# A Runge-Kutta loop of 512 steps: loops of single steps, shared right-hand sides, and side sums on GpSimd

**Profiler page.** One profiled execution on the slowest core, in us unless ns is written; L12 is line 12 of the kernel. 1 busy time (PEld: TensorE's weight loads), 2 busy tenths in 40 slices (PEclk: granted clock), 3 DMA queues, 4 the chain that ended last, 5 costly groups with the idle time before them and its releaser, 6 DMA issues.

```text
span 7579.7 us, 721114 instructions
## 1 busy us (share of the span) xinstructions
PE 6901.3 (91%) x328265; PEld 6471.1 (85%) x328265; DVE 6229.3 (82%) x38002; ACT 1440.8 (19%) x6924; POOL 0.7 (0%) x6
## 2 busy tenths in 40 slices
PE   8999989899898998989989899898998989999999
PEld 7888888888888888888888888888888888888888
DVE  7888878788787888878888788787887878888888
ACT  1111111111111111111111111111111111111111
POOL 0000000000000000000000000000000000000000
PEclk9999999999999999999999999999999999999999
DMA  1000000000000000000000000000000000000000
GB/s 39 1 9 9 0 9 9 9 9 0 9 9 9 9 0 9 9 9 9 0 9 9 9 9 0 9 9 9 9 0 9 9 9 9 0 9 9 6 6 6
DMA packets 15201, 57.68 MB, mean 8 GB/s; under 512 B 1680, under 2 KB 1688, under 8 KB 15008
## 3 DMA queue, kind: packets, MB, share of 16 engines
q1 hardware_dynamic: 15008, 54.57, 2.8%
HBM read 37.79 MB, written 16.78 MB: 7 GB/s over the span
## 4 chain that ended last, share of the span: by engine, by line
PE 45%; DVE 38%; issue 12%; ACT 3%; DVEq 2%; DMA 0%; SPq 0%; ACTq 0%
PE lanes L202 29%; PE lanes L211 14%; DVE turned L406 4%; DVE act_words L366 3%; ACT act_words L309 3%; DVE current L412 3%; DVE known L396 3%; DVE p L439 2%; DVE cubic L389 2%; DVE base L401 2%; DVE m L435 2%; DVE dq L431 2%; DVE act_words L372 2%; DVE p_open L556 1%; DVE m_all L554 1%
## 5 line engine op out<-in xcount | busy, mean ns | idle before, releaser
L202 PE MATMUL lanes<-whole,act_words 128*8 128x128 f32 x131072 | 4395.1, 274 | 471.9 <-ACT act_words L309 386.4
L202 PEld LDWEIGHTS lanes<-whole,act_words 128*8 128x8 f32 x131072 | 3237.5, 90 | 888.0 <-ACT act_words L309 762.9
L211 PE MATMUL lanes<-parts,act_words 128*24 128x128 bf16 x196608 | 3543.4, 220 | 122.9 <-issue 122.5
L211 PEld LDWEIGHTS lanes<-parts,act_words 128*24 128x24 bf16 x196608 | 3230.2, 93 | 127.7 <-issue 123.3
L309 ACT ACTIVATE act_words<-Q 128x32 f32<-128x32 f32 x3072 | 704.8, 229 | 4521.9 <-DVE Q L425 4521.8
L406 DVE STREAM_TRANSPOSE turned<-lanes 128x128 f32<-128x128 f32 x4096 | 1275.8, 311 | 325.5 <-PE lanes L202 140.5
L366 DVE TENSOR_TENSOR act_words<-act_words 128x32 f32<-128x32 f32 x4098 | 774.0, 189 | 347.4 <-ACT act_words L309 302.1
L372 DVE TENSOR_TENSOR act_words<-act_words 128x32 f32<-128x32 f32 x4098 | 690.1, 168 | 17.5
L435 DVE SCALAR_TENSOR_TENSOR m<-p,Q 128x64 f32<-128x64 f32 x2048 | 433.0, 211 | 265.4 <-issue 262.4
L389 DVE SCALAR_TENSOR_TENSOR cubic<-square,Q 128x64 f32<-128x64 f32 x2048 | 459.0, 224 | 104.7
L412 DVE TENSOR_REDUCE current<-turned 128x32 f32<-128x96 f32 x2048 | 542.2, 265 | 0.0
(11 more groups left out here) (52 smaller groups left out, 1762.8 us busy)
## 6 DMA issues: line engine op xcount, KB each, us to landing
x_in<-in_x SPq DMA_DIRECT2D x32, 512.0 KB, 6.3
x_out<-in_x SPq DMA_DIRECT2D x32, 512.0 KB, 4.9
out<-x_out SPq DMA_DIRECT2D x32, 512.0 KB, 4.2
coupling_rows<-in_L_cond_coupling SPq DMA_DIRECT2D x8, 512.0 KB, 7.0
cond_rows<-in_cond SPq DMA_DIRECT2D x1, 32.0 KB
bias_rows<-in_L_cond_bias SPq DMA_DIRECT2D x1, 4.0 KB
```

The source lines that it names most:

```text
L202: mm = eng.matmul(lanes[0][j * LANES:j * LANES + B, :], act_words[s % 2][:, k, 0, :], whole[:, k, j, :, :].rearrange("p c i -> p (c i)"), ...
L211: mm = eng.matmul(lanes[1][j * LANES:j * LANES + PARTS * B, :], held, parts[w][:, k, j, :, :].rearrange("p c i -> p (c i)"), start=(k, w) ...
```

**Timings so far.**

| what | value |
|---|---|
| time, median of 3 | 7574.52 us (7570.08 to 7576.83) |
| the profiled execution's own time | 7581.57 us |
| its span in the profile | 7579.7 us |
| TensorE matmuls busy | 6901.3 us (91%) |
| TensorE weight loads busy | 6471.1 us (85%) |
| VectorE busy | 6229.3 us (82%) |
| ScalarE busy | 1440.8 us (19%) |
| GpSimd busy | 0.7 us (0%) |
| mean granted TensorE clock | 0.988 |

**Computes.**

```python
def _derivative(q, p, drive, coupling, bias):
    i_couple = jnp.tanh(q) @ coupling.T
    dq = q - q ** 3 / 3.0 - p + drive + i_couple + bias
    dp = EPSILON * (q + ALPHA - BETA * p)
    return (dq, dp)

def _rk4_step(q, p, drive, coupling, bias):
    dq1, dp1 = _derivative(q, p, drive, coupling, bias)
    dq2, dp2 = _derivative(q + 0.5 * DT * dq1, p + 0.5 * DT * dp1, drive, coupling, bias)
    dq3, dp3 = _derivative(q + 0.5 * DT * dq2, p + 0.5 * DT * dp2, drive, coupling, bias)
    dq4, dp4 = _derivative(q + DT * dq3, p + DT * dp3, drive, coupling, bias)
    q_next = q + DT / 6.0 * (dq1 + 2 * dq2 + 2 * dq3 + dq4)
    p_next = p + DT / 6.0 * (dp1 + 2 * dp2 + 2 * dp3 + dp4)
    return (jnp.clip(q_next, -CLAMP, CLAMP), jnp.clip(p_next, -CLAMP, CLAMP))

# q = p = cond_2048 at the start; drive of step t is x[:, t, :]; x is (8, 512, 1024), all float32
# output: x + (q after each step)
```

**Change tried.**

- The blocks are gone. TensorE, ScalarE and VectorE each have one loop over all 512 steps, one step per iteration; GpSimd has a loop over rounds of 8 steps, written out.
- x, the condition, the matrix and the bias are laid out by the host in the kernel's own order (the output is laid back likewise), so that no transposes are left. x comes in pieces of four steps, which are read both as the drive and for the output.
- GpSimd makes `forced` (x plus bias), `force` (less p), the differences of q, `m_mid`, `last_force`, and the output's sum: seven 128x64 operations per step.
- VectorE has per stage end `cubic`, then `base = cubic * const + ends`. `less_p`, `known` and `dq` are gone, and the step's end comes from differences of q. The words of the high group's tanh for stage 0 are made at the head of the next iteration, no longer ahead of the loop's branch.
- The matrix's bf16 words are made from rows loaded in order, on ScalarE and VectorE.
- The matmuls and their order in a stage are as before.

```diff
-        def for_blocks(eng, run):
-            run(0, 0, True, False)
-            run(1, 1, True, False)
-            with eng.Fori(1, BLOCKS // 2 - 1) as pair:
-                run(pair * 2, 0, True, True, pair)
-                run(pair * 2 + 1, 1, True, True, pair)
-            run(BLOCKS - 2, 0, True, True)
-            run(BLOCKS - 1, 1, False, True)
-        def count_step(eng, b, t):
-            return eng.snap(b * STEPS + (t + 1))
...
+            def load(h, k):
+                eng.dma_start(x_in[:, h * SOME:(h + 1) * SOME, :, :], x[k]).then_inc(x_loaded[h], 16)
+            def store(h, k):
+                eng.dma_start(out[k], x_out[:, h * SOME:(h + 1) * SOME, :, :]).then_inc(stored[h], 16)
+            eng.dma_start(Q[0][:, :, :], cond).then_inc(cond_loaded, 16)
+            for k in range(CH):
+                eng.dma_start(whole[:, k, :, :, :], coupling[:, k, 0, :, :, :]).then_inc(coupling_loaded, 16)
+                eng.dma_start(rows[:, k, :], coupling[:, k, 1, :, :, :].rearrange("m j c i -> m (j c i)"))\
+                   .then_inc(rows_loaded, 16)
+            eng.dma_start(bias_col[:, :], bias).then_inc(bias_loaded, 16)
+            for h in range(2):
+                load(h, h)
+            with eng.Fori(0, ROUNDS - 1) as r:
+                for h in range(2):
+                    eng.wait_ge(out_made, eng.snap(r * ROUND + ((h + 1) * SOME + 1)))
+                    store(h, eng.snap(r * 2 + h))
+                    load(h, eng.snap(r * 2 + (h + 2)))
+            for h in range(2):
+                eng.wait_ge(out_made, T - ROUND + (h + 1) * SOME + 1)
+                store(h, 2 * (ROUNDS - 1) + h)
+            for h in range(2):
+                eng.wait_ge(stored[h], 16 * (ROUNDS + 1))
...
-                if has_next:
-                    turn_drive(b + 1, 1 - slot, pair + slot)
-                if has_done:
-                    turn_trace(b - 2, slot)
-                with eng.Fori(0, STEPS) as t:
-                    step = count_step(eng, b, t)
-                    for s in range(STAGES):
...
+            with eng.Fori(0, T) as t:
+                step = eng.snap(t + 1)
+                for s in range(STAGES):
+                    eng.wait_ge(act_ready[0][s], step)
+                    for k in range(PER):
...
+            with eng.Fori(0, T) as t:
+                step = eng.snap(t + 1)
+                clips = eng.snap(step + 1)
+                for s in range(STAGES):
+                    after = (s + 1) % STAGES
+                    made = U if s == 3 else Q[s + 1]
+                    for g in range(G):
+                        eng.wait_ge(q_ready[g][s], step)
+                        eng.activation(of_group(act_words[after % 2], g)[:, :, 0, :], of_group(made, g), ACT.Tanh)\
+                           .then_inc(act_ready[g][after], 1)
+                    if s == 3:
+                        eng.wait_ge(q_clipped, clips)
+                    eng.activation(square[after][:, :, :], Q[after][:, :, :], ACT.Square)\
+                       .then_inc(square_ready[after], 1)
...
+            def count(value):
+                return value if isinstance(value, int) else eng.snap(value)
+            def make_forced(t):
+                eng.tensor_tensor(forced[:, :, :], x_in[:, t, :, :], bias_wide[:, :, :], ALU.add)\
+                   .then_inc(forced_ready, 1)
+            def make_force(step):
+                eng.wait_ge(forced_ready, step)
+                eng.wait_ge(p0_ready, step)
+                eng.tensor_tensor(force[:, :, :], forced[:, :, :], p0[:, :, :], ALU.subtract)\
+                   .then_inc(force_ready, 1)
+            def add_x(t):
+                eng.tensor_tensor(x_out[:, t, :, :], Q[0][:, :, :], x_in[:, t, :, :], ALU.add)\
+                   .then_inc(out_made, 1)
+            eng.wait_ge(bias_widened, 1)
+            eng.sem_inc(out_made, 1)
+            for h in range(2):
+                eng.sem_inc(stored[h], 16)
+            eng.wait_ge(x_loaded[0], 16)
+            make_forced(0)
+            make_force(1)
+            def take_round(r, last):
+                for t in range(ROUND):
+                    step = count(r * ROUND + (t + 1))
+                    for g in range(G):
+                        eng.wait_ge(q_ready[g][0], step)
+                    eng.tensor_tensor(gain_one[:, :, :], Q[1][:, :, :], Q[0][:, :, :], ALU.subtract)\
+                       .then_inc(gain_one_ready, 1)
+                    for g in range(G):
+                        eng.wait_ge(q_ready[g][1], step)
+                    eng.tensor_tensor(gain_two[:, :, :], Q[2][:, :, :], Q[0][:, :, :], ALU.subtract)\
+                       .then_inc(gain_two_ready, 1)
+                    eng.wait_ge(m3_ready, step)
+                    eng.tensor_tensor(m_mid[:, :, :], m2[:, :, :], m3[:, :, :], ALU.add).then_inc(m_mid_ready, 1)
+                    eng.wait_ge(p4_ready, step)
+                    eng.tensor_tensor(last_force[:, :, :], forced[:, :, :], p4[:, :, :], ALU.subtract)\
+                       .then_inc(last_force_ready, 1)
+                    next_step = count(r * ROUND + (t + 2))
+                    if not (last and t == ROUND - 1):
+                        after = (t + 1) % ROUND
+                        if after % SOME == 0:
+                            eng.wait_ge(x_loaded[after // SOME], count(r * 16 + (16 if after else 32)))
+                        eng.wait_ge(last_force_ready, step)
+                        make_forced(after)
+                        make_force(next_step)
+                    if t % SOME == 0:
+                        eng.wait_ge(stored[t // SOME], count(r * 16 + 16))
+                    eng.wait_ge(q_clipped, next_step)
+                    add_x(t)
+            with eng.Fori(0, ROUNDS - 1) as r:
+                take_round(r, False)
+            take_round(ROUNDS - 1, True)
...
+            for k in range(CH):
+                eng.wait_ge(rows_loaded, 16 * CH)
+                eng.tensor_tensor(left[:, k, :], rows[:, k, :], upper(rows[:, k, :]), ALU.subtract)\
+                   .then_inc(left_made, 1)
+                eng.wait_ge(left_made, k + 1)
+                eng.tensor_tensor(parts[2][:, k, :, :, :].rearrange("p j c i -> p (j c i)"), left[:, k, :],
+                                  upper(left[:, k, :]), ALU.subtract).then_inc(parts_made, 1)
...
-            def make_known(s, step):
-                eng.wait_ge(less_p_ready[s], step)
+            def make_base(s, step):
                 eng.wait_ge(cubic_ready[s], step)
-                eng.scalar_tensor_tensor(known[s][:, :, :], cubic[s][:, :, :], -1.0 / 3.0, less_p[s][:, :, :],
-                                         ALU.mult, ALU.add).then_inc(known_ready[s], 1)
-            def make_base(s, of, step):
-                eng.scalar_tensor_tensor(base[s][:, :, :], of[:, :, :], AHEAD[s], Q[0][:, :, :],
+                eng.wait_ge(ends_ready[s], step)
+                eng.scalar_tensor_tensor(base[s][:, :, :], cubic[s][:, :, :], -AHEAD[s] / 3.0, ends[s][:, :, :],
                                          ALU.mult, ALU.add).then_inc(base_ready[s], 1)
+            def make_end(end, of, far, near, ready):
+                eng.scalar_tensor_tensor(end[:, :, :], of[:, :, :], far, near[:, :, :],
+                                         ALU.mult, ALU.add).then_inc(ready, 1)
...
-                    eng.wait_ge(p0_ready, step)
-                    eng.wait_ge(q_clipped, step)
-                    eng.wait_ge(drive_ready, drives)
-                    make_m(m0, p0, Q[0], m0_ready)
-                    eng.tensor_tensor(less_p[0][:, :, :],
-                                      drive[slot][:, bass.ds(t, 1), :, :].rearrange("p o c b -> p (o c) b"),
-                                      p0[:, :, :], ALU.subtract).then_inc(less_p_ready[0], 1)
-                    make_cubic(0, step)
-                    make_known(0, step)
-                    eng.wait_ge(m0_ready, step)
-                    step_less_p(1, m0, K)
-                    eng.wait_ge(known_ready[0], step)
-                    make_base(0, known[0], step)
...
-                    make_dq(2, step)
-                    eng.wait_ge(m_mid_ready, step)
-                    eng.scalar_tensor_tensor(m_most[:, :, :], m_mid[:, :, :], 2.0, m0[:, :, :],
-                                             ALU.mult, ALU.add).then_inc(m_most_ready, 1)
-                    eng.wait_ge(dq_ready[2], dqs)
-                    eng.wait_ge(dq_two_ready, step)
-                    eng.scalar_tensor_tensor(dq_three[:, :, :], dq[2][:, :, :], 2.0, dq_two[:, :, :],
-                                             ALU.mult, ALU.add).then_inc(dq_three_ready, 1)
-                    make_cubic(3, step)
-                    make_rest(1, 3, step)
-                    make_known(3, step)
-                    make_last(1, 3, step)
-                    eng.wait_ge(dq_three_ready, step)
-                    eng.wait_ge(known_ready[3], step)
```

(161 more changed lines are left out.)

289 lines of the change are left out of this document (46 added, 243 removed).

**Predicted.** The prediction took a ring through TensorE and VectorE to bound the kernel. Its sum was 512 x 13.45 + 45 = 6931 us, plus 15 us for GpSimd and VectorE interfering: 6946 us, 6860 to 7090 in 8 of 10 cases.

**After the run.** Change in run time: -11.0%.

The changed kernel takes 6737.15 us (median of 4 runs, 6736.18 to 6737.83) against 7573.25 us of the kernel before on the same chip: a ratio of 0.8896, 95% interval 0.888 to 0.8911. The forecast was 6946 us with a range of 6860 to 7090 us. The direction held; the gain was a third larger than forecast.

What follows compares the result with a forecast made beforehand.

Steps and rivals of the forecast that it cites:

- the step shrinks by 0.65 us at its head: First stage of a step: VectorE turns the low lanes near 3003.25, not 3003.89; step from 14.10 to about 13.45 us.
- the blocks' 10 us each go: Block changes: 235.7 us per block against 225.6 us of steps; one loop pays once, about 310 of 320 us go.
- the start stays: Start of the kernel: stays near 45 us; transposes go, but the same matrix is loaded and split.
- the allowance for GpSimd: Added to the sum: 15 us for GpSimd and VectorE in each other's way.
- VectorE is back near 3002.4: Step's head: VectorE goes round the loop's branch right after the clip, which ends at 3001.82, and is back near 3002.4.
- six sums of about 0.13 us each: VectorE behind the branch: rest, cubic, end, last, base and m0 remain before the turn, about 0.13 us each.
- sums saved there lie in slack: Last three stages, 9.78 us together: sums moved to GpSimd or dropped lie beside a nearly full TensorE.
- the forecast's way to slower: GpSimd's seven sums take over 1 us each or hold VectorE up; steps gain 1.5 us, some 7700 us; slower 0.03.

**Why the gain was larger than forecast.**

The forecast was 6946 us, within 6860 to 7090; measured were 6737 us. It had three terms: the step shrinks by 0.65 us at its head (333 us), the blocks' 10 us each go (310 us), and the start stays.

**What the measured 836 us are.** The main cause is that VectorE no longer holds TensorE up at the head of each step: a step within a block took 14.10 us and takes 13.09, about 520 us in all. The second is that there are no blocks any more: about 300 us, from their transposes and long adds and from loops entered anew. The start gives 19 us. Undone one after another, each run against the next, the parts are:

| from | to | us | what it is |
|---|---|---|---|
| 7574.5, kernel before | 7392.9, no transposes, x laid out by the host, old sums, two inner loops of 16 steps | 182 | about 130 at the blocks (transposes, long adds, TensorE's clock, see below), 33 in the steps (14.10 to 14.04 us; the handling of the drive is the likely cause, not shown), 18 at the start (first low `U` at 44.0 instead of 62.5 us) |
| 7392.9 | 7162.1, the same in one loop of 512 steps | 231 | about 171 for the entries into inner loops, 62 in the steps (14.04 to 13.91 us) |
| 7162.1 | 6871.8, new list of sums, five of them on GpSimd | 290 | a shorter list ahead of the turn |
| 6871.8 | 6737.2, the high words behind the branch | 135 | the branch runs beside the tanh |

**The head of the step was the right place, and its size was off.** The forecast took the first of the four stages from 4.32 to 3.67 us; it fell to 3.33, so that 512 steps gave 0.34 x 512 = 174 us more. That is most of the miss of 209 us; the other three stages gave some 15 us, and the start and the allowance for GpSimd the rest. The step of the forecast that failed is "VectorE is back near 3002.4", that is 0.57 us after the end of the clip, the last instruction ahead of the loop's branch. That number was the issue gap of the old kernel, and it was carried over to another loop and another order of work. In the changed kernel the next instruction starts 0.24 us after the end of the clip (3003.50 to 3003.74). The profile puts this idle time down to the tanh, but the tanh ends at 3003.53, so hardly any of it is a wait for it. With the old sums in the single loop the gap was 0.34 us, and in two inner loops 0.46 us, with the same list of sums; with the new list and the high group's words ahead of the branch again it was 0.25 us and the time 6871.8 us. So the gap is no constant of a branch: it depended on the form of the loop, and on which instruction stands behind the branch. Why it does was not shown.

The forecast's other number there, six sums of about 0.13 us each, was right: the sixth starts 0.72 us after the first (3003.74 to 3004.46). VectorE could then have started the turn near 3004.60 (an estimate, from the 0.14 us between two of its sums); it starts it at 3004.71, because TensorE's lanes are done only at 3004.64. So the head gained all that it could, up to TensorE: the turn came 1.21 us after the clip's end (3003.50 to 3004.71) where the forecast had 1.43 us.

A smaller part of the same term: the clip itself starts 1.57 us after the low `U` (3001.73 to 3003.30), where it took 1.70 us (2999.92 to 3001.62). The new order makes `m_all` ahead of `U`, and the low words start at 3002.22, 0.03 us after the tanh has ended; with the old list in the single loop they start later and the clip is at 1.70 us again. 0.22 and 0.13 us together are the 0.34 us, but for rounding.

**The other three stages.** The forecast said that sums saved there lie in slack, beside TensorE. They do: 9.75 us against 9.78. With `force`, both differences, `m_mid` and `last_force` back on VectorE the kernel took 6795.4 us, only 58 us more for 2560 sums of 0.22 us each. So in the changed kernel GpSimd's five sums are worth 58 us, and the greater part of the 290 us in the table's third row is a shorter list; what GpSimd was worth with the high words still ahead of the branch was not run.

**The blocks.** The forecast said 10 us per block beyond its steps, 310 us in all, from transposes, long adds and whatever a newly entered loop costs. The size was right (about 300 us), but it had not said which of these it is. Somewhat more than half is the newly entered loop: with the old sums in inner loops of 16 steps and no transposes the surplus was 5.5 us per entry, of 9.7 us in the kernel before. The other 4.2 us are what the transposes, the long adds and the lower clock make together; they were not taken apart.

What makes an entry dear was shown with the changed kernel's own steps. Run in inner loops of 16, two copies of the code in turn and no transposes, they took 6981.3 us, 244 us more, and the instruction queue moved 190 packets (3.11 MB) instead of 5 (0.08 MB), six packets of 16 KB per entry, while TensorE's weight loads stood idle for up to 1.35 us at a time on issue. With one copy of the code under the same nesting there were 5 packets and 6778.5 us. So some 203 us, 6.5 us per entry, come with instructions loaded anew. Of the other 41 us some 26 are a step longer by 0.05 us throughout, and 12 the entries, 0.4 us each. The granted clock was 0.996 with two copies and 1.000 with one, so a small part of the 203 us may be the clock's.

The Trainium skill (Runtime: NRT & Kernel Launch, section Instruction fetch mechanics) says that instructions are fetched in blocks of 16 KiB, that TensorE holds 2048 of them, and that a branch to what isn't held waits for a fetch. By that page one step fits (327680 matmuls and as many weight loads over 512 steps are 1280 instructions) and two copies, 2560, do not; the packets and the two times here agree. The same section also calls what is held a window of two such blocks; a loop of 1280 instructions would then be fetched anew in every step, and the 5 packets of the whole run speak against that. It says too that kernels prefer full unrolling because of branches; here a rolled loop of one step was the fastest form tried, with next to no issue time (28.0 and 2.8 us of the weight loads' idle time in the whole run). Full unrolling was not tried.

**GpSimd in VectorE's way.** The 15 us allowed for it were not seen as a loss, and the forecast's way to slower, sums of over 1 us on GpSimd, did not come: they took 0.32 to 0.40 us. VectorE's split of the high tanh does grow when it meets a sum of GpSimd:

```profile
3006.64 0.37 POOL L281 TENSOR_TENSOR gain_one<-Q 128x64 f32<-128x64 f32 x1 [2.75 <-DVE Q L381]
...
3006.80 0.26 DVE L334 TENSOR_TENSOR act_words<-act_words 128x32 f32<-128x32 f32 x1
...
3007.96 0.32 DVE L362 STREAM_TRANSPOSE turned<-lanes 128x128 f32<-128x128 f32 x1 [0.37 <-PE lanes L175]
```

The split takes 0.26 us (timeline of the changed kernel), and 0.18 us in the kernel that had this sum on VectorE. But VectorE waits 0.37 us for TensorE afterwards, so it costs nothing. The Trainium skill (SBUF — State Buffer, section SBUF: two separate sides) says that VectorE's operations with two inputs and GpSimd's exclude one another on a shared pair of ports; the trace agrees that both meet, while an overlap of 0.21 us (3006.80 to 3007.01) made the operation longer by 0.08 us only, so it was not shut out for the whole of it.

**The start.** The forecast left it at 45 us; the span less 512 steps of 13.09 us is 33 us. The first low `U` comes at 43.4 instead of 62.5 us.

**What to carry to other kernels.**

When an engine's loop contains a branch, put behind it the work whose input comes late from another engine, so that the branch runs while that input is made; and measure the gap at a branch in the loop in question, since it was 0.24 to 0.57 us for one and the same engine. A loop within a loop also cost in every step here, 0.05 us with the short list of sums and 0.12 us with the long one, not only where it is entered. Read the instruction queue's line on the page: packets in the hundreds say that code is loaded again and again; then try one loop with one copy of its body, small enough to be held, before blocks with work of their own in between. Before sums are moved to another engine, look for the stages in which the engine waits anyway: there they are free on either.

**What was not expected of the hardware.**

- Entering a second copy of a loop body of 1280 TensorE instructions cost about 6.5 us more than entering the same copy again (203 us over 31 entries), in the first pass after the entry, with idle gaps of 0.7 to 1.35 us of the weight loads in the middle of runs of matmuls. Entering the same copy again cost 0.4 us.
- VectorE's idle time behind a loop's branch was 0.57 us in most steps of the old kernel, 0.46 us in the mean with nearly the same list of sums in a nested loop, 0.34 us in a single one, and 0.25 us in a single loop with one wait ahead of the first instruction instead of three. Which of the old kernel's waits and counts makes the difference stays open.
- A 128x64 sum of two float32 tiles took 0.32 to 0.40 us on GpSimd within the steps and 0.22 us on VectorE.
- The granted TensorE clock fell in the step after a block's end. Two stretches of the kernel before (us, busy us of each engine with the number of its instructions, granted clock, DMA share, GB/s), the last step of a block, and the entry into the next with its transposes and first step:

```profile
484.00:498.60 14.60, 13.93 (x695) 13.05 (x688) 12.69 (x79) 2.67 (x13) 0.00 (x0) 1.00 0.00 0
498.60:519.18 20.58, 16.35 (x657) 14.81 (x649) 13.58 (x79) 4.84 (x21) 0.00 (x0) 0.94 0.31 80
```

The first has 1.00 of full speed (2.4 GHz), the second a mean of 0.94, after and during idle time of TensorE. Over the whole run the mean was 0.988 before, 0.996 with two inner loops and 1.0 in the changed kernel. What the clock has of the 182 us between the kernel before and the one with old sums, inner loops and no transposes was not measured by itself.
